# Scaling the keys on ScalarE in place of GpSimd in an expert loop, with a third block buffer

**Profiler page.** How to read it: one execution, slowest core, us unless ns; L and a number is a source line. 1 busy time by engine, 2 the same in 40 slices (tenths; PEclk the granted TensorE clock), 3 DMA queues, 4 the chain that set the end, 5 groups by cost and what they waited for, 6 DMA issues and landing times.

```text
span 571.3 us, 9299 instructions
## 1 busy us (share of the span) xinstructions
PE 549.4 (96%) x3013; PEld 458.4 (80%) x3013; DVE 434.8 (76%) x865; ACT 338.4 (59%) x919; POOL 337.8 (59%) x343
## 2 busy tenths in 40 slices
PE   9999999999999999997799999999999999999997
PEld 5778888888778787875688888887888888788886
DVE  3866777787678776867777788879889999964743
ACT  4878655656545654434566666666776665674332
POOL 4440767678666765504677777778788888830100
PEclk9999999999999999997899999999999999999999
DMA  7600464646456574400011111100000000000011
GB/s 251 286 1 10 115 178 130 171 153 176 141 136 195 140 185 153 140 14 11 19 56 47 48 46 47 33 21 9 20 20 21 18 20 20 10 1 1 1 38 37
DMA packets 38855, 44.55 MB, mean 78 GB/s; under 512 B 4668, under 2 KB 29948, under 8 KB 38556
## 3 DMA queue, kind: packets, MB, share of 16 engines
q1 hardware_dynamic: 38364, 44.02, 25.9%
q10 hardware_dynamic: 448, 0.01, 0.0%
HBM read 34.45 MB, written 9.57 MB: 77 GB/s over the span
## 4 chain that ended last, share of the span: by engine, by line
PE 58%; DMA 16%; DVE 12%; SPq 6%; issue 3%; ACT 3%; POOL 1%; DVEq 0%; ACTq 0%; POOLq 0%
DMA turned<-kblk 16%; PE bank L283 16%; PE bank L284 15%; PE bank L285 15%; SPq L388 6%; PE bank L1439 3%; PE bank L1413 3%; DVE smax L1075 2%; DVE qlo L1064 1%; DVE olo L1093 1%; DVE PTlo L1088 1%; PE bank L1260 1%; PE bank L1381 1%; PE bank L1286 1%; PE bank L1228 1%
## 5 line engine op out<-in xcount | busy, mean ns | idle before, releaser
L533 POOL TENSOR_TENSOR Pm<-Pm,prec 128x512 f32<-128x512 f32 x64 | 69.2, 1082 | 48.9 <-DVE nbias L1079 32.7
L757 ACT ACTIVATE Pm<-bank,nbias,qsc 128x256 f32<-128x256 f32 x128 | 71.9, 575 | 40.5 <-DVE nbias L1079 40.5
L690 ACT ACTIVATE hidhi<-hid 128x512 fp32r<-128x512 f32 x48 | 30.4, 633 | 87.4 <-DVE hid L992 85.4
L283 PE MATMUL bank<-XThi,wlo 128*128 128x512 f32 x192 | 74.8, 390 | 0.0
L284 PE MATMUL bank<-XThi,whi 128*128 128x512 f32 x192 | 74.7, 389 | 0.0
L285 PE MATMUL bank<-XTlo,whi 128*128 128x512 f32 x192 | 74.7, 389 | 0.0
L489 POOL TENSOR_TENSOR wlo<-wraw,whi 128x768 fp32r<-128x768 f32 x24 | 45.8, 1912 | 36.4 <-ACT whi L696 35.5
L988 DVE TENSOR_TENSOR act<-act,CE 128x512 f32<-128x512 f32 x48 | 50.6, 1053 | 20.6 <-ACT act L684 20.4
L996 DVE TENSOR_TENSOR hidlo<-hid,hidhi 128x512 fp32r<-128x512 f32 x48 | 48.9, 1019 | 15.2 <-ACT hidhi L690 13.0
L1075 DVE TENSOR_REDUCE smax<-bank 128x2 f32<-128x512 f32 x64 | 43.8, 685 | 12.7 <-PE bank L285 12.6
L1088 DVE TENSOR_TENSOR PTlo<-bank,PThi 128x512 fp32r<-128x512 f32 x64 | 40.9, 679 | 3.6 <-ACT PThi L762 3.6
(11 more groups left out here) (196 smaller groups left out, 1682.1 us busy)
## 6 DMA issues: line engine op xcount, KB each, us to landing
wraw<-in_moe SPq DMA_DIRECT2D x24, 384.0 KB, 7.3
turned<-kblk SPq DMA_DIRECT2D x32, 256.0 KB, 2.2
kraw<-turned SPq DMA_DIRECT2D x128, 64.0 KB, 2.0
wqraw<-in_wq SPq DMA_DIRECT2D x32, 128.0 KB, 2.1
CE<-combine SPq DMA_DIRECT2D x7, 512.0 KB
wo<-in_wo SPq DMA_DIRECT2D x1, 2048.0 KB, 13.6
wff<-in_wff SPq DMA_DIRECT2D x10, 192.0 KB, 2.5
x<-in_x SPq DMA_DIRECT2D x2, 512.0 KB, 7.3
```

The source lines that it names most:

```text
L283: mm(out, wl_, mhi, start=start, stop=False, skip_group_check=True)
L533: nc.gpsimd.tensor_tensor(pm, pm, prec[par][:, b, :].unsqueeze(2).broadcast_to([P, 2, SEQ]), ALU.mult).then_inc(s_norm, 1)
L757: act_(Pm[par][:, b, i, :], bank[4 + b][:, tile_cols(i, SEQ)], ACT.Exp, bias=nbias[:, b, i:i + 1], scale=qsc[par][:, 2 * b + i:2 * b + i + ...
```

**Starting point.**

| | before |
| --- | --- |
| median of 3 runs | 572.34 us (570.99 to 575.84) |
| the profiled execution: time, span | 573.11 us, 571.3 us |
| TensorE busy | 549.4 us (96%) |
| VectorE busy | 434.8 us (76%) |
| ScalarE busy | 338.4 us (59%) |
| GpSimd busy | 337.8 us (59%) |
| granted TensorE clock, mean | 0.989 |

**Computes.**

```python
# first layer: 32 experts, top 8 cut at a cumulative 0.8; combine is (tokens x experts)
def body(acc, params):
    w_gu, w_d, ce = params
    gu = x @ w_gu.T
    g, u = jnp.split(gu, 2, axis=-1)
    h = jax.nn.silu(g) * u
    return (acc + h @ w_d.T * ce[:, None], None)
...
# second layer: 16 heads of 128
q = (hidden_states @ Wq).reshape(B, Sq, H, D)
k = (encoder_hidden_states @ Wk).reshape(B, Skv, H, D)
q = rmsnorm(q, gq)
k = rmsnorm(k, gk)           # x * rsqrt(mean(x * x) + eps) * g
scores = jnp.einsum('bqhd,bkhd->bhqk', q, k) * scale
```

**Modification.** ScalarE scales a unit by its norms, in four copies with a scale per partition, one slot after the unit's squares and ahead of the weight split. GpSimd keeps the sum with epsilon and the power. `kblk` has three buffers, and the transpose waits for the store of three units before.

```diff
-        kblk = [place(f"kblk{i}", [P, HTILES * HD], at=lnat + 4096 + 2048 * i) for i in range(2)]
+        kblk = [place(f"kblk{i}", [P, HTILES * HD], at=at) for i, at in enumerate((lnat + 4096, lnat + 6144, R + 71680))]
...
-                sp.dma_start(turn_d[u], kblk[u % 2][:]).then_inc(k_stored, 16)
+                sp.dma_start(turn_d[u], kblk[u % 3][:]).then_inc(k_stored, 16)
...
-            def norm_keys(u):
+            def key_scales(u):
 
                 pool.wait_ge(k_squared, HTILES * (u + 1))
                 i = u % 4
                 nc.gpsimd.tensor_scalar(kss[i][:], kst[i][:], HD * EPS, 1.0, ALU.add, ALU.mult).then_inc(k_sum_eps, 1)
                 pool.wait_ge(k_sum_eps, u + 1)
+                if u >= 4:
+                    pool.wait_ge(kn_ok, u - 3)
                 nc.gpsimd.tensor_tensor(rk[i][:], kss[i][:], mhalf[:, 0:HTILES], ALU.pow).then_inc(k_scaled, 1)
-                pool.wait_ge(k_scaled, u + 1)
-                if u >= 3:
-                    pool.wait_ge(k_blocks, u - 2)
-                nc.gpsimd.tensor_tensor(kn[u % 3][:], key_unit(u), rk[i][:].unsqueeze(2).broadcast_to([P, HTILES, HD]),
-                                        ALU.mult).then_inc(kn_ok, 1)
...
+            def keys_scaled(u):
+
+                s.wait_ge(k_scaled, u + 1)
+                if u >= 3:
+                    s.wait_ge(k_blocks, u - 2)
+                for t in range(HTILES):
+                    ins = act_(kn[u % 3][:, t, :], key_unit(u)[:, t, :], ACT.Copy, scale=rk[u % 4][:, t:t + 1])
+                ins.then_inc(kn_ok, 1)
+
             def moe_act(it):
                 for h in range(2):
                     n2 = it * 2 + h
...
                     hidden_high(n2, h, it > 0)
+                    for u in units_at(n2 - 1):
+                        keys_scaled(u)
                     if h == 1 and it + 2 < EXPERT_TILES:
                         split_high(it + 2, (it + 2) % PARTS, (it + 2) // PARTS, it > 0)
...
             def key_blocks(u):
 
                 v.wait_ge(kn_ok, u + 1)
-                if u >= 2:
-                    v.wait_ge(k_stored, 16 * (u - 1))
-                V.transpose(kblk[u % 2][:].rearrange("p (c t i) -> p t c i", c=4, t=HTILES),
+                if u >= 3:
+                    v.wait_ge(k_stored, 16 * (u - 2))
+                V.transpose(kblk[u % 3][:].rearrange("p (c t i) -> p t c i", c=4, t=HTILES),
                             kn[u % 3][:].rearrange("p t (c j) -> p t c j", c=4)).then_inc(k_blocks, 1)
```

More of the change, by code:

```diff
@@ L509, in _ @@
                 for u in units_at(2 * it):
-                    norm_keys(u)
+                    key_scales(u)
                 if it + 2 < EXPERT_TILES:
```

**Estimate beforehand.** TensorE was taken as the bound, beside a ScalarE-VectorE ring without slack. Copies add 11 + 2 = 13 us, less 3.8 us of waits and about 1.5 us of slack: 8 us more, 580 us, range 568 to 588.

**Effect.** Run time went up by 4.1%.

| | before | after |
| --- | --- | --- |
| median | 571.66 us (4 runs) | 595.77 us (4 runs, 594.77 to 596.53) |
| ratio | | 1.0412, 95% interval 1.0367 to 1.0457 |
| the profiled execution: time, span | 573.11 us, 571.3 us | 594.77 us, 593.0 us |
| TensorE busy | 549.4 us (96%) | 555.5 us (94%) |
| VectorE busy | 434.8 us (76%) | 420.6 us (71%) |

The change made the kernel 4.1% slower, some 24 us. All of it lies in the expert loop: from the first `hidhi` to the last one it took 59.29 to 252.36 us of the span before, 193.1 us, and 59.48 to 275.36 us after, 215.9 us. That is 22.8 us more, where the whole span grew by 21.7 us.

What follows compares the result with a forecast made beforehand.

Steps and rivals of the forecast that it cites:

- TensorE is the bound: Expert loop: TensorE is almost never idle, lacking 1.28 us in a disturbed 16 us stretch and nothing in an undisturbed one.
- the ring beside it has no slack: Expert loop, ScalarE and VectorE: one turn takes 8.20 us against TensorE's about 8 us for 36 matmuls.
- the third buffer would take away VectorE's waits for stores: Block transposes: four waits for key-block stores, 9.5 us in all, get one more unit of time each.
- the 3.8 us that were subtracted: TensorE's four waits for the low half of the hidden tile, most of which the third buffer should remove.
- The size of a copy: ScalarE's 128-column copies: 0.23 us each, 0.9 us per unit, estimated below the 0.29 us of a same-size square.
- perhaps 0.2 us is left: Shorter leg, copies ahead of the silu: VectorE's low half and transpose hide most of the 0.9 us per unit.
- The count: Some 20 tiles: about half, with units in both halves, pay 1.1 us, the rest 0.2; 11 + 2 = 13 us.
- slack at the loop's start: Start of the expert loop: about 1.5 us taken off the added time.
- The strongest case against: Without GpSimd's multiply VectorE's low half shortens, the ring swallows the copies, stalls go: 568.5 us; no separate chance given.

**Why the prediction had the direction and missed the size.**

The main cause: ScalarE's four copies per key unit, 1.17 us, were put in series into a ring of ScalarE and VectorE (`hidhi`, weight split, squares, silu, multiply by the combine weights, product, next `hidhi`) that already turned in some 8.0 to 8.2 us per undisturbed tile. TensorE's own work in a tile is 8.16 us (18 matmuls per half, 4.08 us from the first of one half, at 115.13, to the first of the next, at 119.21), so the ring had no slack. A turn has two legs, each from one `hidhi` to the next: a longer one with the weight split in it, 4.79 us before, and a shorter one, 3.41 us. In a tile with units in both halves the turn became 9.64 us or more, and TensorE waited for it. With the same copies moved into the time in which ScalarE waits for VectorE's product the turn was 8.16 us and the kernel took 571.16 us, 1.0002 of before (0.9965 to 1.0038).

The forecast was 580 us, 568 to 588, slower; it came to 595.77. Point by point:

- That TensorE is the bound and the ring beside it has no slack was right (its turn was read as about 8 us from a count of matmuls; the distance of their starts makes it 8.16). ScalarE's 59% busy share said nothing of room: the free time lay at one place in its order, ahead of `hidhi`, and the copies were not put there.
- That the third buffer would take away VectorE's waits for stores was right: with the buffer alone the kernel took 569.58 us, ratio 0.9967 (0.9934 to 0.9999), some 2 us less and not the 3.8 us that were subtracted. In the changed kernel the buffer gave nothing: with two buffers that kernel took 595.96 us, with three 595.77. In the slower loop the waits for stores are gone with either.
- The size of a copy was guessed at 0.23 us and is 0.29 us: 1.17 us per unit, not 0.9. Squares of the same size came every 0.29 to 0.30 us in the trace of before, and were the better guide. In the longer leg this stands almost in full: 4.79 us became 5.80, 1.17 us more less 0.15 us by which VectorE's multiply got shorter (1.49 to 1.34 us).
- The step that failed most was that VectorE would hide the copies in the shorter leg, "perhaps 0.2 us is left". That leg went from 3.41 to 3.84 us, and to 4.43 us where the squares of the next unit also stand between `hidhi` and silu: 0.4 and 1.0 us are left. It had been set by VectorE's transpose and its low half of the hidden tile (`hidlo`), which took up to 1.32 us beside GpSimd's multiply. With that multiply gone the low half takes 0.69 us, VectorE waits, and ScalarE's `hidhi`, copies, squares and silu end last. The relief came on the branch that the copies had just made irrelevant. VectorE's low half and its next multiply by the combine weights in the shorter leg, first before and then after:

```profile
125.07 1.32 DVE L996 TENSOR_TENSOR hidlo<-hid,hidhi 128x512 fp32r<-128x512 f32 x1
126.31 0.68 DVE L988 TENSOR_TENSOR act<-act,CE 128x512 f32<-128x512 f32 x1
```

```profile
135.24 0.69 DVE L1004 TENSOR_TENSOR hidlo<-hid,hidhi 128x512 fp32r<-128x512 f32 x1
136.89 0.69 DVE L996 TENSOR_TENSOR act<-act,CE 128x512 f32<-128x512 f32 x1 [0.96 <-ACT act L681]
```

- The count went wrong with it: it had ten copied units in longer legs at 0.9 us and twenty shorter legs at 0.2, 13 us. By the starts of `hidhi` in both traces, against undisturbed legs of before, 16 of the 32 units lie in longer legs and lengthen them by 1.0 to 1.2 us each, some 17 us. The other 16 lie in shorter legs: five cost 0.4 us and eleven 1.0, some 13 us. Of these 30 us the loop shows 22.8, mostly because four legs of before in which VectorE waited for a store, 6.7 us longer in all than others of their kind, have no such wait after the change. The span grew 1.1 us less than the loop; the forecast had 1.5 us for slack at the loop's start, which no run tests by itself.
- The strongest case against, that VectorE's low half runs shorter and the ring swallows the copies, at 568.5 us, did not occur in the changed kernel, although the low half did run shorter; it nearly did with the copies in ScalarE's wait (571.16 us). There tiles early in the loop even turned in 7.44 to 8.03 us, before `hidhi` came to wait for TensorE. How much of that room comes from the place of the copies and how much from the shorter low half, no run separates.

Not a cause, though the profile after shows it largest: TensorE's 18.3 us of waiting for the low weights. With those weights made later, behind VectorE's multiply, the kernel took 581.63 us, 14 us less, and that wait fell to 8.4 us. What this took away is a collision that the kernel had before as well: GpSimd's subtraction beside VectorE's multiply, which lies in the ring. Splitting the weights ahead of the copies takes much of it away in the other direction (583.40 us). Neither takes the copies out of the ring, and both kernels stay 1.6 to 2.0% slower than before; the kernel with the copies in ScalarE's wait keeps the collision and is as fast as before.

**What to carry to other kernels.**

An engine at 59% can be full where it counts: find the ring that turns at the bound engine's pace, write down each engine's part of one turn, and add work only in the stretch in which its engine waits for the ring. When work leaves one engine and joins another, redo the sum of both branches of each leg, with all that stands in it: here the squares beside the copies, and a VectorE branch that no longer ended last. The wait that grows on the bound engine names the last link to arrive; making that link later is a cheap test of whether it is the cause.

**What the runs showed of the hardware.**

In the kernels before and after, VectorE's 512-column operations on two tiles in SBUF took 0.65 to 0.73 us without GpSimd's work on whole tiles beside them, and 1.26 to 2.08 us when GpSimd's subtraction had begun before them and was still running. Its product of a PSUM bank with a tile took 0.69 us throughout, also in the 21 places where the subtraction ran beside it in the kernel with the low weights made later. Two rows of the kernel before, from VectorE's timeline, show one of each, the multiply beside the subtraction and the product beside GpSimd's power:

```profile
122.09 1.49 DVE L988 TENSOR_TENSOR act<-act,CE 128x512 f32<-128x512 f32 x1 [0.77 <-ACT act L684]
123.68 0.69 DVE L992 TENSOR_TENSOR hid<-bank,act 128x512 f32<-128x512 f32 x1
```

The Trainium skill, "SBUF — State Buffer", section "Who interferes with whom", states that a VectorE instruction with two SBUF inputs contends with a GpSimd instruction that reads SBUF, and that the one that comes second is blocked. The changed kernel agrees to within 0.14 us: its multiply began at 132.41, GpSimd's subtraction ended at 133.20, and 0.79 us of blocking with 0.69 us of its own would make 1.48 us, where 1.34 were measured. GpSimd's multiply of the keys had done the same to VectorE's low half: over the loop that operation took 1,019 ns in the mean before and 693 ns after.

Short copies on ScalarE are shown with a mean duration of 387 ns each, but follow one another every 0.29 us. The Trainium skill, "ScalarE: Activation LUTs", section "Rules for kernel authors", gives about 0.3 us per instruction and 0.83 ns per element, 0.41 us for 128 columns as an estimate from that page. That fits the duration of the row; what counts in a ring is the distance between starts, which the timeline shows.
